# Two message-passing layers on one core: rows of the node phase on VectorE, later loads, and layer 0's self-connection product in another group

## The edit

In the node phase, rows 1 and 3 of each batch of five are written by VectorE (`table_row` in the vector block) and counted by a semaphore of their own; the stores, the zeroing and the reuse of PSUM banks wait for both counts. VectorE finishes the variance of a batch one batch ahead and does the statistics one step earlier; the square root on ScalarE moves from the second step of a batch to the first. GpSimd's loads wait until the node features of tiles 30 to 39 have arrived as well. VectorE's side work is spread over tiles 24 to 47, and with it the transpose of the attributes to tiles of 91 and the first gather indices, which stood after the last tile. In layer 0 the self-connection product, its copy on ScalarE and its addition move from the third group of a pass to the first.

```diff
--- before.py
+++ after.py
@@ -351,6 +351,7 @@
                 w_in = [sem("w_in0"), sem("w_in1")]
                 k_in = [sem("k_in0"), sem("k_in1")]
                 u_in = [sem("u_in0"), sem("u_in1")]
+                loaded_0, loaded_1 = sem("loaded00"), sem("loaded01")
                 zt_ps, zt_done, z69_in, z1_ps = sem("zt_ps"), sem("zt_done"), sem("z69_in"), sem("z1_ps")
                 chk_in = sem("chk_in")
                 chk = sem("chk")
@@ -410,6 +411,7 @@
                     pool.affine_select(out=g_low[:, :], in_=g_low[:, :], compare_op=ALU.is_gt, fill=0.0,
                                        base=0, pattern=[[-1, P]], channel_multiplier=1).then_inc(consts, 1)
                     pool.wait_ge(x_more, 16)
+                    pool.wait_ge(loaded_1, 32)
                     pool.dma_start(by_sup[:, :], dst_flat.rearrange("(g e) -> g e", g=FG)).then_inc(small_in, 16)
                     pool.dma_start(b_i[:, 0, :], base_row[0, 0:ALLSUP].rearrange("(g q) -> g q", q=QUAD)).then_inc(small_in, 16)
                     pool.dma_start(b_i[:, 1, :], base_row[0, 2:ALLSUP + 2].rearrange("(g q) -> g q", q=QUAD)).then_inc(small_in, 16)
@@ -456,10 +458,12 @@
                     pe.wait_ge(z_in, 16)
                     nc.tensor.transpose(tps[0:NT, 0:P], z_sb[:, :], ident[:, :]).then_inc(zt_ps, 1)
 
-                def tensor_end(pe):
+                def tensor_z69(pe):
                     pe.wait_ge(z69_in, 16)
                     pe.wait_ge(zt_done, 1)
                     nc.tensor.transpose(tps[0:TR, 0:NTILE], z69[:, :], ident[0:NTILE, 0:NTILE]).then_inc(z1_ps, 1)
+
+                def tensor_end(pe):
                     pe.wait_ge(z1_done, 1)
                     pe.wait_ge(chk, 1)
                     nc.tensor.transpose(tps[0:1, 0:FG], worst[:, :], ident[0:FG, 0:FG]).then_inc(chk_t, 1)
@@ -551,20 +555,25 @@
                     dve.tensor_scalar(sel[:, :], row_f[:, :], sum_row[:, 0:1], None, ALU.is_equal)
                     dve.tensor_scalar(sel_last[:, :], row_f[0:WIN, TR:2 * TR], sum_row[0:WIN, 1:2], None, ALU.is_equal)
 
-                vector_late = [radial_weight_parts, output_weights_0, output_weights_1, smallest_dst, largest_dst, window_check, rows_of_last_sums, select_last_sums]
-
-                def vector_end(dve):
+                def z_of_tiles(dve):
                     dve.wait_ge(z1_ps, 1)
                     dve.tensor_copy(z1[:, :], tps[0:TR, 0:NTILE]).then_inc(z1_done, 1)
+
+                def first_indices(dve):
+                    dve.wait_ge(big_in, 80)
+                    for j in range(QUAD):
+                        dve.tensor_copy(idx[:, j, :], src_sb[:, j * CHUNKS:(j + 1) * CHUNKS]).then_inc(first_idx, 1)
+
+                vector_late = {24: radial_weight_parts, 29: output_weights_0, 37: output_weights_1, 39: z_of_tiles, 42: smallest_dst, 43: largest_dst,
+                               44: window_check, 45: rows_of_last_sums, 46: select_last_sums, 47: first_indices}
+
+                def vector_end(dve):
                     dve.wait_ge(chk_t, 1)
                     dve.tensor_reduce(out=worst1[:, :], in_=tps[0:1, 0:FG], op=ALU.max, axis=AX.X).then_inc(chk, 1)
                     dve.wait_ge(chk, 2)
-                    dve.wait_ge(big_in, 80)
-                    for j in range(QUAD):
-                        dve.tensor_copy(idx[:, j, :], src_sb[:, j * CHUNKS:(j + 1) * CHUNKS]).then_inc(first_idx, 1)
                     dve.tensor_scalar(flag[:, :], worst1[:, :], 0.0, None, ALU.is_le)
 
-                node_phase(X, {"gpsimd": gpsimd_setup, "tensor": tensor_setup, "tensor_first": tensor_first, "tensor_z": tensor_z, "tensor_end": tensor_end,
+                node_phase(X, {"loaded": (loaded_0, loaded_1), "gpsimd": gpsimd_setup, "tensor": tensor_setup, "tensor_first": tensor_first, "tensor_z": tensor_z, "tensor_z69": tensor_z69, "tensor_end": tensor_end,
                                "vector": vector_setup, "vector_weights": vector_weights, "vector_end": vector_end,
                                "vector_z": vector_z, "vector_late": vector_late,
                                "scalar": scalar_setup, "sync": sync_setup, "sync_after": sync_after, "sync_end": sync_end, "gpsimd_end": gpsimd_end})
@@ -579,7 +588,7 @@
             def hT_tile(t):
                 return hT0[:, :, bass.ds(t * P, P)]
 
-            loaded = [sem(f"loaded{n}{b}") for b in range(2)]
+            loaded = beside["loaded"]
             stats_done = sem(f"stats_done{n}")
             moments = sem(f"moments{n}")
             var_eps = sem(f"var_eps{n}")
@@ -590,6 +599,15 @@
             hT_done = sem(f"hT_done{n}")
             o_ps = sem(f"o_ps{n}")
             row_done = sem(f"row_done{n}")
+            row_dve = sem(f"row_dve{n}")
+            ROWS_DVE = (1, 3)
+
+            def rows_done(eng, last):
+
+                by_dve = len([t for t in range(last) if t % BATCH in ROWS_DVE])
+                eng.wait_ge(row_done, last - by_dve)
+                if by_dve:
+                    eng.wait_ge(row_dve, by_dve)
             rows_out = [sem(f"rows_out{n}{b}") for b in range(2)]
             sums_zero = sem(f"sums_zero{n}")
             MOMENTS = 3
@@ -615,7 +633,7 @@
 
                     def store_rows(first, last):
                         q, r = first // BATCH, first % BATCH
-                        sp.wait_ge(row_done, last)
+                        rows_done(sp, last)
                         sp.dma_start(table[n][first * P:last * P, :].rearrange("(t p) f -> p t f", p=P),
                                      rows2[:, q % 2, r:r + last - first, :]).then_inc(rows_out[q % 2], 16)
 
@@ -655,7 +673,7 @@
                     beside["gpsimd"](pool)
                     pool.wait_ge(loaded[1], 32)
                     for q in range(ZERO_FIRST // BATCH):
-                        pool.wait_ge(row_done, q * (BATCH - 1) + 1)
+                        pool.wait_ge(row_done, q * (BATCH - len(ROWS_DVE)) + 1)
                         zero_sums(q)
                     beside["gpsimd_end"](pool)
                     pool.wait_ge(sums_zero, 32 * (ZERO_FIRST // BATCH))
@@ -711,24 +729,40 @@
                     scale_shift(0)
                     beside["vector_weights"](dve)
                     statistics(0, 1, range(BATCH))
+                    moments_sums(1)
+                    moments_scaled(1)
+                    variance(1)
+                    dve.wait_ge(z_in, 16)
+
+                    def table_row(t):
+                        q, r = t // BATCH, t % BATCH
+                        waits_alone(dve, o_ps, t + 1, 1)
+                        if r == ROWS_DVE[0] and q >= 2:
+                            dve.wait_ge(rows_out[q % 2], 16 * (q // 2))
+                        dve.tensor_scalar(rows2[:, q % 2, r, :], projected(r), z_sb[:, t:t + 1], None, ALU.mult).then_inc(row_dve, 1)
 
                     def batches(i):
                         for b, r, t, s in steps(i):
                             q = 2 * i + b
 
-                            if within(q + 1, 0, NBATCH) and r < 3:
-                                (moments_sums, variance, scale_shift)[r](q + 1)
-                            if within(q + 1, 0, NBATCH) and r == 0:
-                                moments_scaled(q + 1)
+                            if r == 1 and within(q + 1, 0, NBATCH):
+                                scale_shift(q + 1)
                             if within(q + 2, 0, NBATCH):
-                                if r >= 1:
-                                    statistics(i + 1, b, range(r - 1, r) if r < BATCH - 1 else range(r - 1, BATCH))
+                                if r < BATCH - 1:
+                                    statistics(i + 1, b, range(r, r + 1) if r < BATCH - 2 else range(r, BATCH))
+                                else:
+                                    moments_sums(q + 2)
+                                    moments_scaled(q + 2)
+                                    variance(q + 2)
+                            if within(t - 2, 0, NT) and (t - 2) % BATCH in ROWS_DVE:
+                                table_row(t - 2)
                             if t == 2 * BATCH - 3:
                                 beside["vector_z"](dve)
-                            if i == NBATCH // 2 - 1 and t % (2 * BATCH) < len(beside["vector_late"]):
-                                beside["vector_late"][t % (2 * BATCH)](dve)
+                            if t in beside["vector_late"]:
+                                beside["vector_late"][t](dve)
                     for i in range(NBATCH // 2):
                         batches(i)
+                    table_row(NT - 2)
                     beside["vector_end"](dve)
 
                 @block.tensor
@@ -741,7 +775,12 @@
 
                     def project(t, s, r):
                         pe.wait_ge(hT_done, t + 1)
-                        wait_for(pe, row_done, t - BATCH + 1)
+                        if t >= BATCH:
```

(22 more changed lines are left out.)

## The program it belongs to

```python
def _layernorm(x, axis=-1, eps=1e-05):
    m = jnp.mean(x, axis=axis, keepdims=True)
    v = jnp.var(x, axis=axis, keepdims=True)
    return (x - m) / jnp.sqrt(v + eps)
...
# layer 0 (z is the node attribute, one number per node)
s0, s1 = _fctp_scalar_attr(x0, x1, z, W_sc0, W_sc1)   # self-connection
h0, h1 = _fctp_scalar_attr(x0, x1, z, W_l1_0, W_l1_1) # the table that edges gather from
h = jax.nn.silu(edge_features @ W_fc1 / np.sqrt(NEF))
w = h @ W_fc2 / np.sqrt(RN)
e0 = h0[edge_src]
e1 = h1[edge_src]
# products of w, e and edge_attr, then sums over the edges of each destination
ns = jax.ops.segment_sum(mid_s, edge_dst, num_segments=N) * inv
nv = jax.ops.segment_sum(mid_v, edge_dst, num_segments=N) * inv
o0, o1 = _fctp_scalar_attr(ns, nv, z, W_l2_0, W_l2_1)
out0 = c_s * s0 + c_x * o0
out1 = c_s * s1 + c_x * o1
...
h = jnp.maximum(_layernorm(x, axis=-1), 0.0)
x = x + _L0_gnn_ref(h, node_vec1, src, dst, edge_attr_4, edge_attr_12, ...)
h = jnp.maximum(_layernorm(x, axis=-1), 0.0)
x = x + _L1_gnn_ref(h, src, dst, edge_attr_64, edge_attr_4, ...)
```

## The kernel as it stood

| what | value |
|---|---|
| measured | 2204.91 us, median of 3 (2202.95 to 2205.24) |
| profiled execution | 2200.91 us, its span 2199.1 us |
| TensorE, busy share of the span | 94% |
| GpSimd / VectorE / ScalarE | 73% / 71% / 58% |
| gathers (L1157) | 1662, 948 ns each, 1574.8 us busy |
| table rows on ScalarE (L788), until 80 us | 50, mean 391 ns; idle before those from the four even banks 2.9 us, of which 2.7 for the DMA of earlier rows |
| end of the last table row | 65.60 us |
| last VectorE instruction of the node phase (flag, L565) | 68.93 us, 0.13 us long |
| first gather of layer 0 | 70.98 us |
| queueing of the rows' stores by SyncE (L619) | 16.72, 22.02, 31.34, 37.18, 42.68, 48.74 us, and so on |
| queueing of the load of the node attributes by tiles of 91 (L390) | 52.89 us |

### Its profile

One profiled execution on the slowest core, in us unless ns is written; L12 is line 12 of the kernel. 1 busy time (PEld: TensorE's weight loads), 2 busy tenths in 40 slices (PEclk: granted clock), 3 DMA queues, 4 the chain that ended last, 5 costly groups with the idle time before them and its releaser, 6 DMA issues.

```text
span 2199.1 us, 77090 instructions
## 1 busy us (share of the span) xinstructions
PE 2063.9 (94%) x20542; PEld 1504.6 (68%) x20542; DVE 1556.8 (71%) x5123; ACT 1264.9 (58%) x6604; POOL 1597.1 (73%) x1703
## 2 busy tenths in 40 slices
PE   7889999999999999999989999999999999999998
PEld 7667677777767677777756666666666666666665
DVE  4658777776868767777756676776776777776775
ACT  7546565565656556565535565565565565565565
POOL 3667777777777777777747777777777777777775
PEclk9889899998989989898979999999999999999999
DMA  7565454454545445454523444444444444444443
GB/s 220 163 184 135 123 135 124 128 134 118 135 123 138 124 128 133 124 132 121 133 75 101 107 112 107 108 112 108 107 112 108 107 112 108 107 112 107 108 112 85
DMA packets 255406, 267.67 MB, mean 122 GB/s; under 512 B 73376, under 2 KB 219129, under 8 KB 255231
## 3 DMA queue, kind: packets, MB, share of 16 engines
q0 software_dynamic: 81088, 141.05, 25.8%
q1 hardware_dynamic: 142872, 107.26, 17.6%
q10 hardware_dynamic: 31399, 18.79, 3.1%
HBM read 219.44 MB, written 47.43 MB: 121 GB/s over the span
## 4 chain that ended last, share of the span: by engine, by line
PE 65%; issue 8%; ACT 7%; POOL 6%; DMA 6%; DVE 3%; SPq 2%; DVEq 0%; ACTq 0%; POOLq 0%
PE aps L918 25%; PE wps L898 12%; PE wps L896 7%; PE tps L945 7%; POOL G L1157 6%; PE tps L1237 4%; DMA G<-table,idx 3%; PE hps L891 2%; ACT T L1419 2%; PE tps L946 2%; ACT agg_sb L923 1%; DVE Pr L905 1%; ACT agg_sb L928 1%; PE tps L1239 1%; PE tps L1241 1%
## 5 line engine op out<-in xcount | busy, mean ns | idle before, releaser
L1157 POOL DMA_INDIRECT G<-table,idx x1662 | 1574.8, 948 | 546.0 <-issue 445.8
L918 PE MATMUL aps<-Pr,S 128*32 128x160 f32 (+1 forms) x13296 | 721.2, 340 | 50.4 <-DVE Pr L905 38.8
L918 PEld LDWEIGHTS aps<-Pr,S 128*32 128x32 f32 x13296 | 451.2, 111 | 232.5 <-issue 166.1
L905 DVE TENSOR_TENSOR Pr<-wps,G 128x288 f32<-128x288 f32 x1385 | 550.1, 447 | 0.0
L1588 DVE TENSOR_TENSOR wps<-wps,meta_sb 128x96 f32<-128x96 f32 x552 | 145.4, 263 | 380.2 <-PE wps L898 206.4
L898 PE MATMUL wps<-tp_sb,query 64*128 64x224 f32 x1662 | 390.1, 368 | 0.0
L907 DVE TENSOR_TENSOR Pr<-wps,G 128x384 f32<-128x384 f32 x554 | 304.3, 549 | 89.8 <-DMA G<-table,idx 71.3
L1594 DVE TENSOR_TENSOR S<-wps,meta_sb 128x384 f32<-128x384 f32 x552 | 307.0, 556 | 62.5 <-DVE wps L1588 49.4
L896 PE MATMUL wps<-fc_sb,hid 100*128 100x192 f32 x1662 | 341.2, 344 | 0.0
L1403 ACT ACTIVATE agg_sb<-aps 128x64 f32<-128x64 f32 x554 | 122.3, 221 | 375.7 <-PE aps L918 357.9
L898 PEld LDWEIGHTS wps<-tp_sb,query 64*128 64x128 f32 x1662 | 291.0, 187 | 62.2 <-issue 59.3
(11 more groups left out here) (172 smaller groups left out, 1798.2 us busy)
## 6 DMA issues: line engine op xcount, KB each, us to landing
query<-query_t SPq DMA_DIRECT2D x139, 192.0 KB
G<-table,idx POOLq DMA_INDIRECT x1662
rad<-split_d SPq DMA_DIRECT2D x417, 54.0 KB
accin<-acc SPq DMA_DIRECT2D x138, 113.8 KB
acc<-sums SPq DMA_DIRECT2D x544, 20.0 KB
acc<-zero ACTq DMA_DIRECT2D x69, 113.8 KB
split_d<-rad_p SPq DMA_DIRECT2D x70, 108.0 KB
rad_f<-rad_q SPq DMA_DIRECT2D x70, 72.0 KB
```

Source lines behind the costliest of these rows:

```text
L905: return dve.tensor_tensor(out_p[:, :, col:col + 3 * V1].rearrange("p c (d v) -> p c d v", d=3), w[:, :, w_col:w_col + V1].unsqueeze(2).br ...
L918: return nc.tensor.matmul(out_ap, s_ap, p_ap[:, cols], start=start, stop=stop, tile_position=tile)
L1157: pool.indirect_dma_start(out=G[:, j, c, :], out_offset=None, in_=table[n][:, :], in_offset=bass.IndirectOffsetOnAxis(ap=idx[:, j, c:c + 1 ...
```

## Forecast, written ahead of the run

ScalarE was taken to pace the node phase and GpSimd's gathers the edge passes of layer 0. Gains 3.5 + 1.5 + 0.5 less 1 gave 4.5 us, so 2204.9 - 4.5 = 2200.4 us, range 2196 to 2205.

## On the chip

New time over old: 1.0058, so slower.

The changed kernel takes 2221.03 us, median of 6 runs (2214.48 to 2228.93), against 2206.9 us for 6 runs of the kernel before (2202.95 to 2212.7). The ratio is 1.0058, 95% interval 1.0041 to 1.0076, so 9 to 17 us slower. The prediction had 2200.4 us.

What follows compares the result with a forecast made beforehand.

Steps and rivals of the forecast that it cites:

- Rows moved to VectorE: Node phase: ScalarE paces, so 20 of 50 rows moved free at most 5.6 us; 3.5 us of gain counted.
- Loads held back: Node phase, 20 to 40 us: GpSimd's loads held for more node features move DMA traffic, not remove it; 1.5 us gain.
- TensorE's wait for the attributes at tile 37: Node phase, tile 37: TensorE waits for attributes loaded at 52.89 us, behind the store of tiles 25 to 29; 1 us loss.
- VectorE's side work: End of node phase: VectorE's work behind the last row shrinks, but the last store lands little earlier; 0.5 us gain.
- The self-connection product: Edge passes of layer 0: it only changes place, as GpSimd's gathers pace a pass of 15.0 us; counted as nothing.
- The strongest way to the other side: Node phase: VectorE's rows stand behind weight scaling and late loads, TensorE stalls repeatedly; kernel takes 2208 us; slower 0.07.

## Afterwards

### Why the prediction was wrong

The prediction was 2200.4 us, 4.5 us faster; the kernel became 14.1 us slower by the medians, 0.58% (0.41 to 0.76%) by the ratio. The main cause is the node phase, which ends 13.7 us later (first gather at 84.64 us against 70.98; in a second kernel with the same node phase 81.34 us). There engines that execute in order wait for transfers that the change queued later or asked for sooner, and behind the long waits TensorE ran at the lower of its two clock levels. With three edits of the node phase undone together (GpSimd's loads early again, the transpose of the node attributes behind the last tile, all table rows on ScalarE) the ratio fell from 1.0058 (1.0041 to 1.0076) to 1.0007 (0.9989 to 1.0025), and the first gather came at 73.97 us. So most of the loss comes with these three; what is left is at most 0.25%. One of them was also made alone: late loads on the kernel before give 1.0024 (1.0009 to 1.0040), about 5 of the 13 us. How the rest divides is open, as said at the end of this section.

**Rows moved to VectorE, forecast 3.5 us of gain: the step that failed is that ScalarE alone sets the pace.** In the row of the profile that has ScalarE busy for 19.80 of 20 us TensorE is busy for 19.77, and the forecast did not weigh it. With the rows moved ScalarE did fall to 14.11 us (with waits in it), but where nothing is in the way two square roots of ScalarE, one per batch of five tiles, lie 4.92 us apart with rows on VectorE and 4.95 to 5.03 us before. That is about 0.1 us per batch, some 1 us over the phase. The forecast took a share of ScalarE's saved pitch (5.6 us) for a gain; TensorE needs nearly as long for a tile as ScalarE did (0.95 us before the change, 4.75 us for five), and ScalarE waits for its transposes instead: 9.0 us in 16 waits of the first 85 us, in the variant with the loads early, the attributes' transpose last and VectorE's weight scaling at tile 41, against 4.0 us in 7 waits before.

**Loads held back, forecast 1.5 us of gain: wrong sign, and the largest step in the node phase.** Holding GpSimd's loads until the features of tiles 30 to 39 were in did speed up the first batches: the sixth square root of the phase comes at 30.20 us, against 37.05 before. Then the loads shared the DMA engines with the rows' stores. A store sent at 26.35 us freed its buffer only at 38.87 us and both writers of rows stood for 7 us; then GpSimd's copy of 2.98 us fell on the instructions with which VectorE prepares the next batch, and one of 0.16 us took 2.93 us. The step that failed is the 1.5 us of credit for traffic that is moved and not removed: it priced what the move frees, and not which stores the loads then meet. With this one edit on the kernel before, the kernel took 2208.49 us, ratio 1.0024 (1.0009 to 1.0040), and its rows waited 6.2 us for a store, where they had waited 2.7 us. Undone in the changed kernel it brought the first gather from 84.64 to 77.77 us and the ratio from 1.0058 to 1.0045, with intervals that overlap.

The Trainium skill says in "GPSIMD Engine Reference", section "Specifications", that GpSimd's SBUF interfaces are shared with VectorE, and that it contends with VectorE instructions that read two SBUF inputs or run in a two-port mode. The trace agrees: the 2.93 us instruction has two SBUF inputs and ended with GpSimd's.

The Trainium skill also says in "DMA: Bandwidth & Descriptors", section "Queues, rings and completion order", that a DMA engine takes turns between its queues packet by packet. The 12.5 us of that store beside GpSimd's loads fits it; no run here separates the share of each queue.

**TensorE's wait for the attributes at tile 37, forecast 1 us of loss: right place, too small.** TensorE waited 3.5 us, as the load was queued 4 us behind a store, and what was left out is the clock: it fell to 1.2 GHz and stayed there from 61 to 79 us, where a tile took 1.65 us instead of 0.95. With the transpose put back behind the last tile (and the loads early) the first gather came 3.5 us sooner, but the time did not move (2214.04 against 2214.33 us).

The Trainium skill says in "TensorE: Matmul & The Clock Gate", section "Part 1: The HAM clock gate", that an idle TensorE is clocked at half rate and that activity releases the gate. The first half agrees with the trace (granted clock 0.71 in the stretch of the wait, 0.50 after it). The second is seen only late: the engine was busy for all of the 14 us from 65 to 79 us at 0.50, and the granted clock rose in the microsecond behind them (0.92).

**VectorE's side work, forecast 0.5 us of gain from a shorter end: too simple.** The scaling of layer 1's weights moved to tile 37, where it waited 3.4 us for its loads and stood ahead of the last batch's variance. With GpSimd's loads early, the attributes' transpose last and even all rows back on ScalarE, the square root of that batch still came 2.06 us late, TensorE idled for 2.13 us and the first gather was at 73.97 us. With the scaling at tile 41 that wait was gone, and TensorE waited 0.59 and 1.09 us for VectorE's rows instead. Before the change this work ran behind the last statistics, the last two square roots lay 4.95 us apart, and VectorE ended at 69.06 us, 1.9 us ahead of the first gather. Yet with all rows on ScalarE and the scaling still at tile 37 the kernel took the time of the kernel before (ratio 1.0007, 0.9989 to 1.0025), so there the spread of the side work costs at most 0.25%.

**The self-connection product, counted as nothing.** Moved alone it gave a ratio of 1.0005 (0.9988 to 1.0021), and moved back in the changed kernel 1.0044 (1.0027 to 1.0061) against 1.0058 (1.0041 to 1.0076). So it is not the main cause. GpSimd's pace was read rightly: 160 gathers in 200 us, before and after. Whether it costs up to some 5 us stays open. In the profiles layer 0 took 1048 to 1059 us from first to last gather in the seven kernels with the product in the first group and 1045 to 1049 us in the three with it in the third. These are single executions: the longest and the shortest lie 14.0 us apart, and their executions lay 8.3 us above and 6.0 us below the medians of their kernels. The granted clock differs with them: from 10 to 20 us behind the first gather it was 0.51 to 0.55 in four executions, whose layer 0 took 1054 to 1059 us, and 0.71 to 0.83 in the other six, with 1045 to 1055 us. Behind the first 100 gathers a smaller difference remains, 919 to 921 us with the product in the first group against 915 to 918.

**The strongest way to the other side** was named with its mechanism (late loads, VectorE's work ahead of its rows, TensorE stalled) and priced at 2208 us, 3 us over the kernel before, without a sum. The one wait of 3.5 us with eleven slow tiles behind it is more than that. It was given 0.07.

What stays open: the time does not follow the first gather in every variant. Here is how much slower each kernel is than the one before (its ratio less 1, times 2206.9 us), beside how much later its first gather is in its profile:

| kernel | slower by | first gather later by |
|---|---|---|
| kernel before, only the loads late | 5.3 us | 6.4 us |
| kernel before, only the product moved | 1.1 us | -0.2 us |
| changed kernel | 12.8 us | 13.7 us |
| the same, product moved back | 9.7 us | 10.4 us |
| the same, loads early | 9.9 us | 6.8 us |
| loads early, attributes' transpose last | 8.6 us | 3.3 us |
| these, and all rows on ScalarE | 1.5 us | 3.0 us |
| loads early, attributes last, scaling at tile 41 | 12.1 us | 3.4 us |
| the same with the loads late | 13.2 us | 7.1 us |

In four variants 3 to 9 us lie behind the first gather. All four have rows on VectorE and the product in the first group; so has the changed kernel, where nothing is left over. The intervals of the ratios reach 3 to 6 us to either side and the first gather scatters by some 3 us, so part of this is noise. That rows on VectorE cost some us beyond the node phase is a rival that is not settled: moving them back, with all else kept, took the ratio from 1.0039 (1.0012 to 1.0066) to 1.0007 (0.9989 to 1.0025) at nearly the same first gather, and no trace shows where the time went.

### What to carry to other kernels

Work that an engine does beside a pipeline needs two things read for its new place: when its inputs land there, and what stands behind it in that engine's order; spreading it out evenly says neither. Transfers that are moved later meet other transfers, so look for which buffer's release goes through the same DMA engines. And price a long wait of TensorE at its length plus the tiles that follow at the low clock, here 0.7 us per tile for eleven tiles after a wait of 3.5 us; that is an upper bound, as other engines may wait there too. Last, a milestone of one profiled execution is not a time: undoing two edits moved the first gather by 10.4 us and the ratio by 0.19%, so judge a cause by both.

### What the runs showed of the hardware

- A VectorE instruction on 128x5 elements took 2.93 us beside a GpSimd copy of 2.98 us, and another 1.65 us beside a GpSimd instruction of 1.70 us; elsewhere they take 0.16 and 0.17 us. The second has a single SBUF tensor as input. Before the change one took 0.85 us, and not 0.17, beside a GpSimd cast of 0.88 us.
- TensorE stayed at 1.2 GHz from 61 to 79 us while its records show it busy for all of the 4 us from 61 to 65 and all of the 14 us from 65 to 79 us.
- The start of the pipeline scatters by up to 3 us between executions (ScalarE's third square root at 14.99 and at 18.06 us in two kernels with the same code up to there), and 9 or 10 runs of a kernel spread over 8 to 21 us; single profiles of layer 0 differed by 14 us (1045 to 1059 us) where the median times of their kernels differed by 1.4 us.
